# Shifts, experts' residual, biases and orders of the last stage of a fused encoder layer

## What was changed

- GpSimd makes the inner, outer and output shifts (-mean times inverse deviation) with a product by -1 and a second product, and adds the experts' shift for groups 0 to 2. VectorE did both.
- The DRAM scratch has the layout of `xE`: 4 quadrants of 32 partitions, 4 chunks. It is first filled with zeros; each group is stored in four transfers instead of one, and `xE` is loaded in one transfer instead of four.
- VectorE writes two of the last group's four output tiles, and ScalarE the other two after it, before ScalarE's stores of the experts.
- TensorE: `second_bias(2)` and `shared_w1(1)` come ahead of `shared_w2(0)`, and `shared_w1(2)` behind the experts' second bias.
- ScalarE: `z_affine(3)` comes ahead of `outer_normal(3)`, and `output_normal(0)` behind both last gelus.
- VectorE: `output_sum(1)` and the last experts' inputs come ahead of the output statistics.

```diff
 def store_group(engine, g):
             else:
                 engine.wait_ge(last_ok, 1)
+                engine.wait_ge(last_half_ok, 1)
...
+            sp.wait_ge(zeroed, 2)
+            sp.dma_start(io["scratch"].rearrange("i s c d -> (i s) c d"), xE[:]).then_inc(blank, 16)
+            sp.wait_ge(blank, 16)
             for g in range(NGRP):
                 sp.wait_ge(x4_ok, g + 1)
-                sp.dma_start(io["scratch"].rearrange("b n d -> n b d")[:, group(g), :],
-                             X4[0:NEXP, group(g), :]).then_inc(parked, 16)
-            sp.wait_ge(parked, 16 * NGRP)
-            sp.wait_ge(zeroed, 2)
-            for i in range(EQ):
-                sp.dma_start(xE[QUADRANT * i:QUADRANT * i + NSEQ],
-                             io["scratch"].rearrange("b (c i) d -> i b c d", i=EQ)[i]).then_inc(xe_in, 16)
+                for c in range(NEXP // EQ):
+                    sp.dma_start(io["scratch"][:, group(g), c], X4[c * EQ:(c + 1) * EQ, group(g), :]).then_inc(parked, 16)
+            sp.wait_ge(parked, 16 * NGRP * (NEXP // EQ))
+            sp.dma_start(xE[:], io["scratch"].rearrange("i s c d -> (i s) c d")).then_inc(xe_in, 16)
...
 TensorE's list
             second_bias(1)
+            second_bias(2)
+            shared_w1(1)
             shared_w2(0)
-            shared_w1(1)
             z_transposes(2)
-            second_bias(2)
             shared_w2(1)
-            shared_w1(2)
             second_bias(3)
             experts_second_bias()
+            shared_w1(2)
...
 ScalarE
             def z_affine(g):
                 if g == LAST:
-                    act.wait_ge(ze_ok, NGRP)
+                    act.wait_ge(ze_last, 1)
...
+            def last_half():
+                act.wait_ge(shift_out, NGRP)
+                act.wait_ge(last_ok, 1)
+                for b in range(GRP // 2, GRP):
+                    s = LAST * GRP + b
+                    last = nc.scalar.activation(res[:, s], banks[W2_BANK[LAST]][:, b * 128:(b + 1) * 128], ACT.Identity,
+                                                bias=shift3[:, OUT, s:s + 1], scale=rstd3[:, OUT, s:s + 1])
+                last.then_inc(last_half_ok, 1)
...
             z_normal(3)
+            z_affine(3)
             outer_normal(3)
-            z_affine(3)
-            output_normal(0)
             gelu_experts()
             gelu_shared(3)
+            output_normal(0)
             output_normal(1)
             output_normal(2)
+            last_half()
             act.wait_ge(ne_ok, 1)
...
 VectorE's list
             gained(0)
             outer_sums(0)
-            inner_shift(0)
             residual_sum(1)
             residual_moments(1)
-            outer_shift(0)
             gained(1)
             outer_sums(1)
-            inner_shift(1)
             residual_sum(2)
             residual_moments(2)
-            outer_shift(1)
-            experts_inputs(0)
+            experts_scale(0)
             gained(2)
             outer_sums(2)
             residual_sum(3)
-            inner_shift(2)
             residual_moments(3)
-            outer_shift(2)
+            experts_scale(1)
             gained(3)
-            experts_inputs(1)
             outer_sums(3)
+            experts_scale(2)
             output_sum(0)
-            inner_shift(3)
             z_normal_rest()
+            output_sum(1)
+            experts_scale(3)
+            last_experts_shift()
             output_statistics(0)
-            outer_shift(3)
-            experts_inputs(2)
-            experts_inputs(3)
-            output_sum(1)
-            output_shift(0)
             output_statistics(1)
             experts_bias()
-            output_shift(1)
             output_statistics(2)
             experts_sums()
-            output_shift(2)
             output_statistics(3)
             experts_output()
             last_output()
...
 GpSimd
+            def minus_mean(i, j, g):
+                nc.gpsimd.tensor_tensor(minus3[:, i, group(g)], mv3[:, j, group(g), 0], k.minus_one[:],
+                                        ALU.mult).then_inc(moved, 1)
+                pool.wait_ge(moved, next(moves))
+
+            def shift_of(i, j, g, rstd_sem, done):
+                pool.wait_ge(rstd_sem, g + 1)
+                nc.gpsimd.tensor_tensor(shift3[:, i, group(g)], minus3[:, j, group(g)], rstd3[:, i, group(g)],
+                                        ALU.mult).then_inc(done, 1)
...
             inverse_ln3(0)
+            inverse_inner(0)
             inverse_outer(0)
             inverse_ln3(1)
+            inverse_inner(1)
             inverse_outer(1)
             inverse_ln3(2)
+            experts_shift(0)
+            inverse_inner(2)
             inverse_outer(2)
             inverse_ln3(3)
+            experts_shift(1)
+            inverse_inner(3)
+            experts_shift(2)
             inverse_outer(3)
```

More of the change, by code:

```diff
@@ L122, in allocate @@
     k.half_neg = sb(ctx, "half_neg", [128, NSEQ])
+    k.minus_one = sb(ctx, "minus_one", [128, GRP])
     k.rows = {n: sb(ctx, "row_" + n, [128, 128]) for n in
@@ L156, in allocate_last @@
         sb(ctx, "ffstats", [128, 3, NSEQ, 6]), sb(ctx, "ffmv", [128, 3, NSEQ, 2]), sb(ctx, "ffvar", [128, 4, NSEQ]),
-        sb(ctx, "ffrstd", [128, 4, NSEQ]), sb(ctx, "ffshift", [128, 4, NSEQ]))
+        sb(ctx, "ffrstd", [128, 4, NSEQ]), sb(ctx, "ffshift", [128, 4, NSEQ]), sb(ctx, "ffminus", [128, 3, NSEQ]))
 def allocate_attention(k, ctx):
@@ L318, in mixer_and_attentions @@
         allocate_attention(k, ctx)
-        R3, N3, N5, zT, gT, moments_of, mv3, var3, rstd3, shift3 = k.last_tiles
+        R3, N3, N5, zT, gT, moments_of, mv3, var3, rstd3, shift3, minus3 = k.last_tiles
         X4, res = k.x1, k.xres
@@ L347, in mixer_and_attentions @@
         shift_inner, shift_outer, shift_out = k.sems(ctx, "ff", "shift_inner shift_outer shift_out")
-        gained_ok, x4_ok, z_normal_ok, z_half_ok, out_ok, last_ok = k.sems(
-            ctx, "ff", "gained_ok x4_ok z_normal_ok z_half_ok out_ok last_ok")
+        gained_ok, x4_ok, z_normal_ok, z_half_ok, out_ok, last_ok, last_half_ok, blank = k.sems(
+            ctx, "ff", "gained_ok x4_ok z_normal_ok z_half_ok out_ok last_ok last_half_ok blank")
+        moved, ze_last = k.sems(ctx, "ff", "moved ze_last")
         block = ctx.enter_context(nc.Block())
@@ L699, in experts_w1 @@
             def experts_w1():
-                pe.wait_ge(ze_ok, NGRP)
+                pe.wait_ge(ze_ok, LAST)
+                pe.wait_ge(ze_last, 1)
                 pe.wait_ge(ld_w1e, 16)
@@ L1305, in outer_sums @@
                                         ALU.add).then_inc(var_outer, 1)
[L1307 to L1315, removed]
             def z_normal_rest():
                 vec.wait_ge(zT_mm, LAST - 1)
+                vec.wait_ge(rstd_inner, NGRP)
                 for b in range(GRP // 2, GRP):
@@ L1324, in z_normal_rest, with experts_scale @@
                 last.then_inc(z_half_ok, 1)
-            def experts_inputs(g):
+            def experts_scale(g):
                 if g < LAST:
@@ L1331, in experts_inputs, with last_experts_shift @@
                     vec.wait_ge(zT_mm, g + 1)
-                out = zE[:, group(g), :]
-                nc.vector.tensor_tensor(out, quarter(ZT_BANK)[:, :, 0:NEXP],
+                nc.vector.tensor_tensor(zE[:, group(g), :], quarter(ZT_BANK)[:, :, 0:NEXP],
                                         k.gainT[:, 0:NEXP].unsqueeze(1).to_broadcast([128, GRP, NEXP]),
                                         ALU.mult).then_inc(ze_scaled, 1)
-                vec.wait_ge(ze_scaled, g + 1)
+            def last_experts_shift():
+                vec.wait_ge(ze_scaled, NGRP)
+                out = zE[:, group(LAST), :]
                 nc.vector.tensor_tensor(out, out, k.shiftT[:, 0:NEXP].unsqueeze(1).to_broadcast([128, GRP, NEXP]),
-                                        ALU.add).then_inc(ze_ok, 1)
+                                        ALU.add).then_inc(ze_last, 1)
             def output_sum(g):
@@ L1354, in output_statistics @@
                                         ALU.add).then_inc(var_out, 1)
[L1356 to L1359, removed]
             def last_output():
                 vec.wait_ge(rstd_out, NGRP)
-                for b in range(GRP):
+                for b in range(GRP // 2):
                     s = LAST * GRP + b
@@ L1376, in experts_sums @@
                 vec.wait_ge(e2_mm, 1)
-                vec.wait_ge(xe_in, 16 * EQ)
+                vec.wait_ge(xe_in, 16)
                 nc.vector.tensor_tensor(rE[:], quarter(E2_BANK), xE[:], ALU.add).then_inc(re_ok, 1)
@@ L1634, in inverse_ln3, with inverse_inner @@
                                         ALU.pow).then_inc(rstd_ln3, 1)
-            def inverse_outer(g):
+            def minus_mean(i, j, g):
[6 more added lines that the diff above has]
+                                        ALU.mult).then_inc(done, 1)
+            moves = count(1)
+            def inverse_inner(g):
```

(18 more changed lines are left out.)

## The program it belongs to

```python
x = _layernorm(x + attn_ref(x, ...))
x = _layernorm(x + xattn_ref(x, ctx_1024, ...))     # ends in layernorm(x + ff, ln3_g, ln3_b)
x = _layernorm(x + ffn_ref(x, ...))

def ffn_ref(x, ...):
    xe = x[:, :16, :]
    y = _layernorm(xe, g_e, b_e)
    h = gelu(einsum('bnd,ndh->bnh', y, W1_e) + b1_e)
    out_e = einsum('bnh,nhk->bnk', h, W2_e) + b2_e
    yr = _layernorm(x[:, 16:, :], g_s, b_s)
    out_s = gelu(yr @ W1_s + b1_s) @ W2_s + b2_s
    return concatenate([out_e, out_s], axis=1)
```

## Where the time went without the edit

| | |
|---|---|
| time, median of 3 runs | 500.81 us (499.67 to 501.25) |
| the profiled execution | 499.44 us |
| its span in the trace | 497.6 us |
| TensorE busy | 471.0 us (95%) |
| VectorE busy | 384.3 us (77%) |
| ScalarE busy | 366.9 us (74%) |
| GpSimd busy | 257.2 us (52%) |
| mean granted clock of TensorE | 0.995 |

### Its profile

How to read it: one execution, slowest core, us unless ns; L and a number is a source line. 1 busy time by engine, 2 the same in 40 slices (tenths; PEclk the granted TensorE clock), 3 DMA queues, 4 the chain that set the end, 5 groups by cost and what they waited for, 6 DMA issues and landing times.

```text
span 497.6 us, 14153 instructions
## 1 busy us (share of the span) xinstructions
PE 471.0 (95%) x4668; PEld 433.1 (87%) x4668; DVE 384.3 (77%) x1847; ACT 366.9 (74%) x1390; POOL 257.2 (52%) x355
## 2 busy tenths in 40 slices
PE   8778999999999999999999999999999999999892
PEld 7768889999998999999999999999999997798671
DVE  3678778888988877887787777777777777538875
ACT  4647888778677788877778887777777778836763
POOL 3656356676566555555545444445544555633432
PEclk9999999999999999999999999999999999999997
DMA  8750000000000005000000000000000000400003
GB/s 229 238 207 1 1 3 1 2 2 2 1 3 1 2 4 125 1 3 1 3 1 2 2 2 2 3 2 3 1 1 3 1 2 4 168 1 1 6 7 96
DMA packets 15720, 14.18 MB, mean 28 GB/s; under 512 B 2848, under 2 KB 13344, under 8 KB 15520
## 3 DMA queue, kind: packets, MB, share of 16 engines
q1 hardware_dynamic: 14080, 12.81, 8.3%
q10 hardware_dynamic: 1568, 0.47, 0.4%
HBM read 12.10 MB, written 1.18 MB: 27 GB/s over the span
## 4 chain that ended last, share of the span: by engine, by line
PE 70%; DVE 15%; ACT 5%; issue 4%; DMA 2%; POOL 2%; SPq 1%; POOLq 0%; DVEq 0%; ACTq 0%
PE late_bank L592 11%; PE late_bank L544 10%; PE late_bank L561 10%; PE late_bank L576 10%; PE late_bank L72 8%; PE late_bank L74 8%; PE late_bank L73 8%; ACT P L839 3%; DVE P L1104 3%; DVE ffstats L1260 2%; PE late_bank L601 1%; DMA x<-in_xT 1%; PE late_bank L621 1%; PE late_bank L622 1%; PE late_bank L623 1%
## 5 line engine op out<-in xcount | busy, mean ns | idle before, releaser
L839 ACT ACTIVATE P<-P,at_negmax 128x128 f32<-128x128 f32 x512 | 199.0, 397 | 79.1 <-DVE at_negmax L1104 79.1
L1535 POOL TENSOR_TENSOR P<-P,at_inv 128x512 f32<-128x512 f32 x128 | 136.6, 1079 | 122.3 <-DVE at_inv L1114 122.2
L1130 DVE COPY at_PT<-late_bank 128x512 f32<-128x512 f32 x128 | 87.7, 688 | 35.4 <-PE late_bank L544 35.4
L1104 DVE CUSTOM_DVE_ANT_0 P<-late_bank,maskb 128x128 f32<-128x128 f32 x512 | 110.4, 286 | 2.4 <-PE late_bank L561 2.4
L839 ACT ACTIVATION_READ_ACCUMULATOR P<-P,at_negmax 128x1 f32 x512 | 100.3, 196 | 0.0
L544 PE MATMUL late_bank<-ident,P 128*128 128x128 f32 x512 | 76.4, 273 | 2.0 <-DVE at_negmax L1104 1.0
L544 PEld LDWEIGHTS late_bank<-ident,P 128*128 128x128 f32 x512 | 59.8, 140 | 8.5 <-issue 4.0
L561 PE MATMUL late_bank<-at_k,at_q 64*128 64x128 f32 x1024 | 65.8, 278 | 0.9 <-DVE at_k L1122 0.9
L561 PEld LDWEIGHTS late_bank<-at_k,at_q 64*128 64x128 f32 x1024 | 59.7, 188 | 4.8 <-issue 1.2
L576 PE MATMUL late_bank<-at_PT,V 128*64 128x128 f32 x1024 | 63.0, 276 | 0.0
L576 PEld LDWEIGHTS late_bank<-at_PT,V 128*64 128x64 f32 x1024 | 55.2, 137 | 3.9
(11 more groups left out here) (197 smaller groups left out, 1062.3 us busy)
## 6 DMA issues: line engine op xcount, KB each, us to landing
ctxT_raw<-in_ctxT SPq DMA_DIRECT2D x1, 1024.0 KB, 8.7
out<-xres SPq DMA_DIRECT2D x4, 224.0 KB, 2.6
x<-in_xT SPq DMA_DIRECT2D x1, 768.0 KB, 11.0
xres<-in_x SPq DMA_DIRECT2D x1, 768.0 KB, 14.9
tap_rows<-in_short_wT SPq DMA_DIRECT2D x3, 192.0 KB, 5.0
sa_wq_raw<-in_sa_wq SPq DMA_DIRECT2D x1, 512.0 KB, 6.9
sa_wk_raw<-in_sa_wk SPq DMA_DIRECT2D x1, 512.0 KB, 9.6
sa_wv_raw<-in_sa_wv SPq DMA_DIRECT2D x1, 512.0 KB, 11.2
```

Of the source, the lines that this page charges most:

```text
L839: last = nc.scalar.activation(P[:, n % 2, h, :], P[:, n % 2, h, :], ACT.Exp, scale=-1.0, bias=negmax[:, n % 2, h:h + 1], accum_out=total[: ...
L1104: last = nc.vector.tensor_tensor_reduce(P[:, n % 2, h, :], score_bank(h), k.maskb[:, cols(n)], scale=1.0, scalar=3.0e38, op0=ALU.add, op1= ...
L1130: nc.vector.tensor_copy(PT[:, HQ * g:HQ * g + HQ, :], banks[T_BANK[g % 2]][:].rearrange("p (h l) -> p h l", h=HQ)).then_inc(pt_ok, 1)
L1535: nc.gpsimd.tensor_tensor(tile, tile, inv[:, n % 2, HQ * g:HQ * g + HQ].unsqueeze(2).to_broadcast([128, HQ, 128]), ALU.mult).then_inc(norm ...
```

## On the chip

The edit hardly moved the run time (-0.45%).

| | before | after |
|---|---|---|
| time, median | 500.54 us (16 runs) | 497.79 us (16 runs) |
| ratio to before, 95% interval | | 0.9955 (0.9936 to 0.9973) |
| profiled execution, its span | 499.44 us, 497.6 us | 498.26 us, 496.3 us |

The kernel is 0.45% faster, about 2.2 us (the medians lie 2.75 us apart).

The account below looks back on a forecast made before the run. The prediction took the last group's path through VectorE, X4 and the DRAM transfers to set the end. Terms +0.3 +0.9 -1.9 +0.2 +0.3 = -0.2, taken as -1.0 for a sooner store, gave 499.8 us (498.3 to 501.3).

Parts of the forecast that it names:

- The transfers set the end; TensorE had been done 2 us sooner: Last stage: TensorE finished the experts' bank by 486.5 us, the last load landed at 488.42, so transfers set the end.
- Transfers by themselves: Scratch transfers of group 3: four store issues for one +0.9 us, one load issue for four -1.9, longer load +0.2.
- The store: Group 3's X4 store: landing as now assumed; a sooner one (median about 2 us, not 3.7) moved -0.2 to -1.0.
- VectorE's relief: Shifts and one experts' addition per group leave VectorE: last inner variance near 474.3 us instead of 475.68; GpSimd's products 0.3 each.
- X4 of group 3, 0.3 us later: ScalarE, last `z_affine` first: X4 ends 6.6 us after the last inner variance instead of 4.9, near 480.9, 0.3 later.
- The tail, +0.3 us: Behind the experts' residual sum: halving the last output's 1.37 us between VectorE and ScalarE gives nothing and may cost 0.3.

## Looking back

### Why the prediction was wrong

The forecast was 499.8 us, and 497.79 us was measured. What follows is counted in us from one mark, the start of the last sixteen products of the attention's output projection. VectorE's sum of the experts' results and their residual (the experts' residual sum) waits for two chains: for TensorE, which multiplies twice for the experts, and for the residual, which leaves ScalarE as `X4` of the last group and goes through DRAM.

The main cause of the gain is that TensorE's chain into this sum begins sooner: the experts' first products start at 37.65, and at 40.07 and 40.51 in two profiles of the kernel before. With the store and the loads put back as they were, and every other part of the change kept, the ratio to the kernel before was 0.9964 (0.9942 to 0.9986), where the whole change has 0.9955. In that kernel the residual goes as in the second profile of the kernel before: X4 ends at 39.93 (39.98 there) and the first load is issued at 41.55 (41.62). But TensorE's second products end at 44.91 and not at 47.74, and the sum starts at 45.83 and not at 47.82. The new transfers bring it to 45.20. Given to the kernel before by themselves, they left the ratio at 0.9992 (0.9968 to 1.0015): the products started at 40.04 and ended at 46.67, and the sum started at 46.73. Six profiles were taken of kernels with TensorE's order of before (one with idle products in its hole), and in five of them these products ended the sum's wait. In four of these five the second products ran at a lowered clock (1.56 to 1.94 us, and 1.08 at full clock), but so they did in the changed kernel (1.93).

The times alone don't separate 0.9964 from 0.9992, as the intervals overlap; the cause rests on times and traces together. Less loss of clock isn't most of it: TensorE's mean granted clock was 0.989 in 31 executions of the kernel before and 0.991 in the ten of the changed kernel with the old transfers, and straight lines through time and clock of each set lie 1.5 us apart at 0.99 (an estimate).

- *The transfers set the end; TensorE had been done 2 us sooner.* This is the step that failed. It was read from one execution, in which the last store had landed in 3.7 us. In a second profile of the same kernel that store landed in 1.6 us and the sum started no sooner, at 47.82, since TensorE's products ended only at 47.74; the granted clock was 0.89 from 482 to 485 us of that trace and 0.54 from 485 to 488. The forecast had no term for the products' earlier start. It left out that the last group's transposes (`z_transposes(3)`) wait 1.0 us for VectorE's reading of group 2's, and that TensorE has a hole of 2.5 us ahead of group 2's transposes.
- *Transfers by themselves: about -0.8 us (four store issues +0.9, load issues -1.9, load +0.2), and more if the store lands sooner.* Against the changed kernel with the old transfers, the sum starts 0.6 us sooner in the changed kernel (45.20 and 45.83): about the right size, in a kernel where the residual comes last. In the kernel before, TensorE ended the wait and hid most of it.
- *The store.* Its landing of 3.7 us was carried into the sum, with -0.8 us more as a guess. From the end of X4 to the first load issue the first profile of the kernel before and the changed kernel's show 3.71 and 2.47 us, so this term measured -1.2 and not +0.9 us. That is the late landing of one execution and not the form: a store of the old form landed in 1.58 us in the changed kernel, and against the second profile of the kernel before (1.64 us from X4 to the load issue) the four stores cost 0.8 us, as forecast.
- *VectorE's relief.* The last inner variance was forecast 1.4 us sooner and came 1.3 us sooner. With the inner and outer shifts put back on VectorE it came 0.94 us later, and the span behind the mark grew by 0.55 us. Right in mechanism, and in size about right, though GpSimd's products take 0.2 and not 0.3 us.
- *X4 of group 3, 0.3 us later.* It ended 0.09 us sooner, 6.2 us behind the last inner variance and not 6.6. That this order costs X4 over a microsecond was right, too: with X4 first it ended 1.24 us sooner. But the span fell only by 0.2 us, as TensorE's products ended the next two waits.
- *The tail, +0.3 us.* It measured +0.3 us (9.08 to 9.37).

Between the first profile of the kernel before and the changed kernel's the terms add up: X4 -0.09, X4 to load issue -1.24, load issue to sum -1.35, tail +0.29, together -2.39 us, the difference of 56.96 and 54.57. But that sum tells only where the time went along one chain, and it counts the store's late landing as a gain. With TensorE's order as before, the sum never started sooner than 46.15 in any profile, whatever the transfers were.

What stays open: how the gain divides between the filled hole in TensorE's list, the order of VectorE's list and the 1.3 us of relief. VectorE's sooner reading of group 2's transposes is needed: with the output statistics put back ahead of it in the changed kernel the ratio was 0.9995 (0.9972 to 1.0019), where the whole change has 0.9955 (0.9936 to 0.9973). That run delays both chains, though: the experts' first products started at 39.42, and the first load was issued at 44.18 and not at 42.35. And the reading order isn't enough (0.9995 alone in the kernel before, 0.9987 with the new transfers). The hole filled with idle products and nothing else gave 1.0007. TensorE's new order with the change's own work wasn't tried by itself. Nor do two profiles tell how often each chain came last in the kernel before.

### What to carry to other kernels

Where one instruction waits for two chains, take the end time of each, and ask how either could have come out in another execution: a wait's named releaser is the last one of that execution alone. Here a second profile of the kernel before showed the second chain, with nothing changed. An order that makes TensorE wait a microsecond should be priced with what its clock may do afterwards, and a part that gives nothing alone can be needed for the whole.

### What the runs showed of the hardware

- The granted clock fell in executions of both kernels after, or some microseconds after, TensorE had stood idle: 0.53 us of work from 470 to 473 us, then 0.68 from 473 to 476 us (the kernel before, profiled again); 1.47 us of work from 476 to 479 us, then 0.66 from 479 to 482 and 0.50 from 482 to 488 us (the changed kernel with VectorE's reading put later). The first profile of the kernel before had the same hole (0.52 us of work from 470 to 473 us) and kept 1.00 up to 488 us. At 0.5, which is 1.2 of 2.4 GHz, the experts' 32 first products of 16 columns took 6.85 us in place of 3.64, and the 32 second products 1.93 in place of 1.08. The Trainium skill, page "TensorE: Matmul & The Clock Gate", section "What's actually happening", says that a monitor sets one of two rates by how busy TensorE has been; the two levels agree with the rows, and that the same list kept its clock in one execution and lost it in another is run to run in these traces.
- A 32 KB store of 64 rows landed in 1.6 us in 16 of the 20 cases that five profiles hold, in 2.2 to 2.4 us in three, and in 3.66 us once. In that one, 75 of its 80 packets moved from 481.4 to 482.2 us together with two loads of instructions (16 KB and 8 KB), and the last five came between 483.2 and 483.5 us. In the second profile of the kernel before, where the load of instructions came just behind the packets, the store landed in 1.6 us. Cause not shown: one occurrence. The Trainium skill, page "DMA: Bandwidth & Descriptors", section "Latency and other measured facts", puts an access to the memory at 0.2 us on average and up to 2 us under high load; the trace shows little load there (16 GB/s in the mean over this store), so it doesn't bear out high load as the cause of the gap.
